# Taking the unused TensorE products out of a six-stage decoder kernel

## What was changed

`stay_warm` and all its calls are taken out, and `transpose_x` loses the argument that gave it a number. No other instruction changes.

```diff
--- before.py
+++ after.py
@@ -402,14 +402,7 @@
             XT = (xh, xl)
             tok = [slice(P * t, P * t + P) for t in range(TT)]
 
-            def stay_warm(n, bank=0):
-
-
-                for _ in range(n):
-                    mm(ps[:, bank, :], split_w["wqB"][0][:], split_w["w1C"][0][:, 0:512])
-
-            def transpose_x(b, k, src, idle):
-                stay_warm(idle)
+            def transpose_x(b, k, src):
                 for t in range(TT):
                     pe.wait_ge(xn_ok, normed(k - 1) + t + 1)
                     ins = pe.transpose(YB[:, tok[t]], src[:, t], ident[:])
@@ -598,7 +591,6 @@
                 s = B_
                 pe.wait_ge(xl_ok, 2)
                 mm3(ps[:, 7, :], cols(split_w["wqB"], slice(0, P)), XT).then_inc(s["q_mm"], 1)
-                stay_warm(8)
                 pe.wait_ge(s["kb"], 1)
                 pe.wait_ge(s["vm"], 1)
                 pe.wait_ge(s["q"], 1)
@@ -612,8 +604,6 @@
                             ins = mm3(ps[:, g, 0:4 * CPAD], (qb_h[:, tok[i]], qb_l[:, tok[i]]), (kb_h[:, at], kb_l[:, at]))
                         ins.then_inc(s["score"], 1)
                     m = n - 3
-                    if m == 0:
-                        stay_warm(8, 6)
                     if 0 <= m < 2 * TT:
                         pe.wait_ge(s["norm"], m + 1)
                         for g in range(2):
@@ -713,22 +703,19 @@
                         ins.then_inc(s["down"], 1)
 
             small_heads_kv(b)
-            stay_warm(2, 2)
             attention(b, att["A"], TT, 1)
-            transpose_x(b, 1, x0, 22)
+            transpose_x(b, 1, x0)
             small_heads(b)
-            transpose_x(b, 2, x1, 18)
+            transpose_x(b, 2, x1)
             gelu_experts(b)
-            transpose_x(b, 3, x0, 22)
+            transpose_x(b, 3, x0)
             diagonal_attention(b)
-            stay_warm(16)
             pe.wait_ge(xn_ok, normed(0))
             pe.transpose(OB[:, 0:CTX], cz[0:CTX, :], ident[0:CTX, 0:CTX]).then_inc(xt_mm, 1)
-            transpose_x(b, 5, x0, 11)
+            transpose_x(b, 5, x0)
             attention(b, att["E"], TT + 1, 5)
-            transpose_x(b, 6, x0, 20)
+            transpose_x(b, 6, x0)
             swiglu_experts(b)
-            stay_warm(18)
 
 
         @block.scalar
```

## The program it belongs to

```python
x = _layernorm(x + _L0_attn_ref(x, ...))         # 16 heads of 64, softmax(q k^T / 8) v, w_o
x = _layernorm(x + _L0_xattn_ref(x, ctx, ctx))   # 16 heads of 8, 77 context keys
x = _layernorm(x + _L0_ffn_ref(x, ...))          # 8 experts, top 2, gelu
x = _layernorm(x + _L1_attn_ref(x, ...))         # 16 heads, only the diagonal of softmax(q k^T), times v
x = _layernorm(x + _L1_xattn_ref(ctx, x, ...))   # 16 heads of 64, keys are the context and x
x = _layernorm(x + _L1_ffn_ref(x, ...))          # 8 experts, top 1, plus a shared one: silu(gate) * up
```

## Baseline

| | |
|---|---|
| time, median of 3 runs | 2067.68 us (2066.96 to 2068.13) |
| profiled execution, its time and its span | 2066.77 us, 2065.5 us |
| mean granted TensorE clock | 0.901 |
| TensorE busy | 1735.9 us (84%), 9360 products |
| VectorE, ScalarE, GpSimd busy | 1356.6, 797.8, 831.8 us |
| the unused products (w1C_h by wqB_h, 128x512) | 580 in 152.0 us of TensorE |

### Its profile

The page is one execution under the profiler, slowest core; times in us unless marked ns, Lnnn a source line. Parts: engine busy times, 40 slices in busy tenths (PEclk is TensorE's granted clock), DMA queues, the critical chain, the costliest instruction groups (busy, mean ns, idle before and its releaser), DMA issues. The chain is left out here.

```text
span 2065.5 us, 24468 instructions
## 1 busy us (share of the span) xinstructions
PE 1735.9 (84%) x9360; PEld 1048.7 (51%) x9360; DVE 1356.6 (66%) x2081; ACT 797.8 (39%) x1350; POOL 831.8 (40%) x526
## 2 busy tenths in 40 slices
PE   3997577999799857899979984889997988488989
PEld 2456445446544644545554563544564457264456
DVE  4876574874487658486559665768645967566855
ACT  3442372441243336344125343534323524453421
POOL 0562261670056236266015532536502543344640
PEclk9999867999899977799989997689998999678999
DMA  8001100002000110000200011000010001100020
GB/s 320 1 1 72 35 27 0 1 1 84 7 1 1 72 40 22 0 1 1 84 7 1 1 72 49 13 1 1 18 66 7 1 1 73 54 8 1 1 79 10
DMA packets 32905, 63.62 MB, mean 31 GB/s; under 512 B 20103, under 2 KB 25864, under 8 KB 30088
## 3 DMA queue, kind: packets, MB, share of 16 engines
q1 hardware_dynamic: 32776, 61.92, 8.3%
HBM read 50.12 MB, written 11.80 MB: 30 GB/s over the span
## 5 line engine op out<-in xcount | busy, mean ns | idle before, releaser
L325 POOL TENSOR_TENSOR arena<-arena 128x1024 f32<-128x1024 f32 x224 | 543.3, 2425 | 465.0 <-ACT arena L765 446.4
L390 PE MATMUL ps<-arena_r 64*128 64x512 f32 (+3 forms) x2752 | 551.0, 443 | 168.2 <-DMA arena_r<-k_scratch 105.8
L390 PEld LDWEIGHTS ps<-arena_r 64*128 64x128 f32 (+2 forms) x2752 | 282.2, 199 | 476.5 <-ACT arena L765 122.9
L765 ACT ACTIVATE arena<-ps 128x1024 f32<-128x1024 f32 (+1 forms) x288 | 294.8, 1023 | 368.3 <-PE ps L390 368.3
L913 DVE TENSOR_REDUCE minus_max<-ps 128x2 f32<-128x1024 f32 x256 | 308.8, 1206 | 154.2 <-PE ps L390 154.1
L390 PE MATMUL ps<-arena 128*64 128x512 f32 (+1 forms) x1152 | 299.6, 617 | 0.0
L932 DVE RECIPROCAL over_sum<-ps 128x256 f32<-128x256 f32 x128 | 221.5, 1741 | 106.2 <-PE ps L390 106.2
L310 POOL TENSOR_TENSOR rstd<-veps,neg_half 128x2 f32<-128x2 f32 (+1 forms) x60 | 40.8, 695 | 504.9 <-DVE veps L881 504.9
L1094 DVE TENSOR_REDUCE negm<-ps 128x2 f32<-128x1024 f32 x128 | 148.9, 1210 | 90.0 <-PE ps L390 90.0
L834 ACT ACTIVATE arena<-ps,negm 128x512 f32<-128x512 f32 x256 | 171.4, 776 | 90.6 <-DVE negm L1094 90.6
L390 PE MATMUL ps<-w1C_h,wqB_h 128*128 128x512 f32 x580 | 152.0, 417 | 0.0
(11 more groups left out here) (188 smaller groups left out, 2310.6 us busy)
## 6 DMA issues: line engine op xcount, KB each, us to landing
att_w<-w_scratch SPq DMA_DIRECT2D x8, 3072.0 KB, 10.2
arena_r<-q_scratch SPq DMA_DIRECT2D x16, 256.0 KB
arena_r<-k_scratch SPq DMA_DIRECT2D x32, 128.0 KB
w_scratch<-arena_r SPq DMA_DIRECT2D x1, 3072.0 KB, 12.1
w_scratch<-att_w SPq DMA_DIRECT2D x1, 3072.0 KB, 21.4
att_wo<-woA_dram SPq DMA_DIRECT2D x5, 512.0 KB, 10.7
att_wo<-woE_dram SPq DMA_DIRECT2D x4, 512.0 KB, 12.1
q_scratch<-arena SPq DMA_DIRECT2D x8, 192.0 KB, 2.8
```

The source lines that it names most:

```text
L325: nc.gpsimd.tensor_tensor(acc[p % 2][0:r], first[0:r], pt[(nk * p + k) % SLOTS][0:r], ALU.add).then_inc(s["padd"], 1)
L390: return pe.matmul(out, lhsT, rhs, start=start, stop=stop, skip_group_check=True)
L765: nc.scalar.activation(pt[i % SLOTS][0:n].rearrange("p (hh t) -> p hh t", hh=2), ps[0:n, 0:2, :], ACT.Exp).then_inc(s["prob"], 1)
```

## Timing with the edit

The kernel now needs 1.0% more time.

The kernel takes 2087.1 us after the change (2086.4 to 2090.4) against 2067.3 us before: a ratio of 1.0105, 95% interval 1.0083 to 1.0127. It is slower, by 20 us where 44 us were forecast, and the time lies 1 us under the low end of the range.

What follows compares the result with a forecast made beforehand. It took TensorE to bound the gelu and gated experts and VectorE to pace the small heads; 2.7 + 2.7 + 3.5 + 1.6 + 0.5 = 11.0 us a batch, 44 us for four, gave 2112 us, range 2088 to 2140.

Steps and rivals of the forecast that it cites:

- Few stand in the way of useful work: Ten places a batch: 145 unused products nearly all fill layer-norm waits; removal brings transposes at most some tenths of a microsecond earlier.
- The price of a cold start: First attention's start: slices granted 0.50, 0.50 and 0.65 of the clock lose 2.7 us; gated experts should lose about that.
- bound by TensorE, full in their rows: Gelu and gated experts: TensorE limits them, at clock 1.00 from the start; each should lose about 2.7 us a batch.
- The small heads: Paced by VectorE (1.97 of 2 us); at half clock TensorE limits for a while: 3.5 us a batch with query projection.
- The diagonal attention: Before its transfers only six query and key products lie on the path, 0.27 us each: 1.6 us more a batch.
- The attentions: Second is at 0.50 soon after its start despite 27 products, first already starts cold: together 0.5 us a batch.

## Looking back

### Why the prediction was wrong

**The main cause of the outcome.** Without the unused products TensorE is at half clock, 1.2 GHz, at the start of each stage or within 1.5 us of it, and the work takes longer, by about 37 us in all; but three of the ten blocks of unused products (2 before the first attention, 22 before the small heads, 20 before the gated experts) had held up useful work for about 17 us, and that came back. 37 - 17 = 20 us, the measured difference; the 17 are read from the traces and the 37 are what is left, so that the sum comes out is no proof of it. By stage, for four sequences:

| us | change of the stage | hold-up that went | what is left: the clock |
|---|---|---|---|
| first attention | -2.7 | -4.0 | 1.2 |
| small heads | 4.0 | -6.6 | 10.6 |
| gelu experts | 3.0 | | 3.0 |
| diagonal attention | 4.8 | | 4.8 |
| second attention | 6.5 | | 6.5 |
| gated experts | 4.5 | -6.4 | 10.8 |

The hold-up is read from the traces: how long after the last normed tile the transposes end (8.7 and 8.5 us over four sequences before the small heads and the gated experts, 2.1 us each after the change), and how long after the previous stage the first attention's first product starts (4.0 us less). The last column is the rest, worked out before rounding. The 4.0 us are the least certain: in a second profile of the unchanged kernel the same start came 2.0 us earlier without any change, so the held-up time lies between 15 and 17 us and the clock's share between 35 and 37 us.

**"Few stand in the way of useful work" failed.** Here the forecast failed most: about 17 of the 24 us that it missed by. It took each block to fill a wait and allowed some tenths of a microsecond for earlier transposes; before the small heads and the gated experts alone they ended 13 us earlier over four sequences. It read one row, 22 products in 5.98 us from 673.60, and did not look at what followed: that block ends near 679.6 us, while the first normed tile begins at 676.76 us. The blocks ran long because they began at half clock themselves: the 20 before the gated experts took 6.41 us in the second sequence and held the transposes up by 2.0 us; in the first, where the clock was up, they took 4.82 us and held them up by 0.4 us. With the three blocks cut to their waits, the small heads and the gated experts were 7 us shorter each, over four sequences, and nothing of that was given back in them. The time of that kernel was nevertheless that of the kernel before (2060.0 against 2062.5 us, interval of the ratio 0.9979 to 1.0009). Its profiled run lost 5 us in the diagonal attention, which none of the three blocks directly precedes; why is open.

**The price of a cold start was right where TensorE paces.** The forecast read 2.7 us a sequence from the first attention's start, where three slices of 2 us were granted 0.50, 0.50 and 0.65 of the clock. The gated experts lost 10.8 / 4 = 2.7 us. With the products before them alone taken out, the stage grew by 3.6 us in all and the kernel's time did not move by an amount that shows (ratio 1.0008, 0.9993 to 1.0023), since the hold-up went too.

**Applying it to the gelu experts failed.** The step was "bound by TensorE, full in their rows", for 2.7 us a sequence. The profile's page warns that ends of products are modelled, so a full row is no proof; VectorE's rows show 28 accumulations in 8.50 us without a gap, both before and after. VectorE routes first and then works off what TensorE has ready, so 0.74 us a sequence was lost, all of it by the time the routing products were done. That slack is limited: with the products before the gelu experts alone taken out the half clock lasted 2 us longer in three sequences, VectorE waited for TensorE, and the stage lost 1.6 to 1.8 us in each of them. The whole kernel then took 13 us more (2075.4 us), of which the stage accounts for 6; the rest is open.

**The small heads were sized about right, in part by luck**, 10.6 / 4 = 2.65 us for 3.5. The forecast put the loss at the stage's start, but VectorE's first maximum came 8.9 us after the first normed tile (676.76 us before, 679.75 us after) both times, hold-up and half clock having cancelled. In the second sequence the rest of the loss lies 20 us further on, where the clock fell once more. In the third sequence it did not fall there, and the stage took 40.15 us after 40.48 before: with 1.8 us of hold-up gone, the cold start alone cost 1.5 us, and about 3.0 us in the other three sequences with the second fall. VectorE's rows at both places, before and then after:

```profile
685.65 0.80 DVE L1013 TENSOR_REDUCE negm<-ps 128x8 f32<-128x616 f32 x1 [1.29 <-PE ps L390]
...
697.80 0.80 DVE L1013 TENSOR_REDUCE negm<-ps 128x8 f32<-128x616 f32 x1 [0.72 <-PE ps L390]
```

```profile
688.67 0.80 DVE L1000 TENSOR_REDUCE negm<-ps 128x8 f32<-128x616 f32 x1 [2.08 <-PE ps L390]
...
702.38 0.80 DVE L1000 TENSOR_REDUCE negm<-ps 128x8 f32<-128x616 f32 x1 [2.27 <-PE ps L390]
```

**The diagonal attention** lost 1.2 us a sequence for 1.6. **The attentions** were mis-sized: 0.5 us a sequence together, measured 1.9, nearly all in the second. The second attention's row at 0.50 was read as a start that is cold in spite of its 27 products, but in the second sequence that half clock ended at 836 us, 11 us after the last normed tile, and after the change at 845 us, 13 us after it; a further stretch at half clock also ended later. The stage took 168.2 to 168.4 us in three sequences before, 170.2 us in the first, and 170.2 to 170.6 us in all four after. With the 27 products alone taken out it cost 0.2 us in three sequences and 4.7 us in one, so this size depends on when the clock returns.

The forecast put the clock at 44 us in all, against about 37 us. That these are near is luck too: the gelu experts were put 8 us too high and the attentions 6 us too low.

**How far the two stages with the largest loss account for it.** With products put back only before and within the small heads and before the gated experts, 34 of 145 a sequence, the two stages were 22.6 us shorter than after the change, and the kernel's ratio to the kernel before went from 1.0105 to 1.0043, which is 13 us. So over half of the loss is shown to be won back there; that the whole kernel won 13 us and not 22.6 is not explained.

Had every microsecond at half clock cost half a microsecond, the mean clocks of 0.901 and 0.851 (2 x 0.099 x 2065 = 409 us and 2 x 0.149 x 2086 = 622 us at half) would give 106 us instead of 37. The Trainium skill, page "TensorE: Matmul & The Clock Gate", section "Terms", states that sum (throttled time times the share of pulses lost) as the penalty. The traces do not agree with it here: much of the half clock cost nothing, as in the gelu experts, where it lasted about 7 us and the stage lost 0.74.

### What to carry to other kernels

A product that only keeps TensorE's clock up delays what stands behind it in TensorE's program: compare where the block ends with when the awaited data is there, in several iterations, since the same 20 products took 4.8 us at full clock and 6.4 us where they began at half clock. Eight and ten products did for the gated experts and the small heads what 20 and 22 did; that the shorter blocks make the whole kernel faster is not shown. Price a cold start only where the next stage is paced by TensorE, and find the pacer from gaps on the engine that ends last, not from a busy share.

### What the runs showed of the hardware

The kernel before, unchanged, ran between 2058.5 and 2068.7 us. One source shows within a single trace: in its first attention the first pair of heads took 12.53 us in the second sequence, where the half clock lasted until 569 us and the pair began at 564 us, and 10.57 us in the third, where the clock was back at 1074 us as the pair began. The same code meets the clock's return at another point, 2 us apart in these two sequences.

How long an attention takes goes with this return, in all eight traces. In the second attention a stretch at half clock ended 42.3 to 43.3 us after the first normed tile in 16 of the 32 sequences, and these took 168.2 to 168.6 us; in 15 it ended at 43.9 to 45.7 us, and these took 169.4 to 170.8 us; in one it ended at 49.3 us, and that took 172.8 us. In the first attention (without each trace's first sequence) it ended by 30.6 us in 12, which took 139.2 to 140.6 us, and at 33.6 to 36.8 us in 12, which took 141.5 to 144.1 us. Both kinds occur in the unchanged kernel. Its first two second attentions started at 309.04 and 820.23 us and took 170.2 and 168.2 us; the slices in which the clock came back:

```profile
core 0: us, PE busy (x) PEld busy (x) DVE busy (x) ACT busy (x) POOL busy (x), PEclk, DMA share, GB/s
...
354.00:356.00 2.00, 2.00 (x14) 1.07 (x14) 0.31 (x1) 0.55 (x1) 0.73 (x1) 0.94 0.00 0
...
862.00:864.00 2.00, 2.00 (x12) 0.78 (x12) 1.28 (x2) 0.00 (x0) 1.98 (x1) 0.79 0.00 0
```

So a difference of 2 us in one stage of one profile of this kernel means little, and sums over four sequences mean more, though the first attention's sum still differed by 2.4 us between two profiles of the same code.
